# Attention tower on one core: two context chunks per batch in float16 parts, with ScalarE copying the context

## The diff under test

- Context chunks 4 and 5 of batches 1 to 14 are made from float16 parts: ScalarE copies the exponentials to float16 (the high part), VectorE subtracts that from the float32 exponentials (the low part), and TensorE adds three float16 terms (high x high, low features x high, high features x low) to the bank. In the next turn chunks 6 and 7 come ahead of 4 and 5; the normed features' float16 parts (`hl`) have two places in turn so that they last until then.
- ScalarE instead of VectorE copies the finished context; its two squares and VectorE's turn are put in another order.
- In the opening the first batch of the second pair gets a place in spare PSUM (`ps_bc`) and its hidden rows are made straight after those of the first pair; the filler matmuls (`keep_awake`) after the first two steps go.
- Batch 12's output goes the way of the batches before it (split, turned by DMA, added) rather than through transposes on TensorE. The gather of wide rows for batch 14 is issued after the transposition of that turn.

```diff
...
+import itertools
 import math
...
 LAYER_SCALE = W_SCALE * H_SCALE
+SPLIT_CHUNKS = (4, 5)
+FIRST_SPLIT = 1
 WI_SCALE = 64.0
...
         h3_end = at("h3_end", [P, T], F32, 24 * T)
+        probs_part = at("probs_part", [P, 2, 2, T], F16, 24 * T)
         rows_x = at("rows_x", [P, EXPANDED, PARTS * 2, NG, P], F16, 8 * T)
...
         y_t_end = xsq
-        hl = sb("hl", [P, NT, 2 * D], F16)
+        hl = sb("hl", [P, 2, NT, 2 * D], F16)
         hi_lo = sb("hi_lo", [P, 2, T], F16)
...
         ps_a = ctx.enter_context(nc.psum_tensor("ps_a", [P, HALF], F32))
-        ps_b = ctx.enter_context(nc.psum_tensor("ps_b", [P, HALF], F32))
-        ps_c = ctx.enter_context(nc.psum_tensor("ps_c", [P, HALF], F32))
+        ps_bc = ctx.enter_context(nc.psum_tensor("ps_bc", [P, T], F32))
+        ps_b, ps_c = ps_bc[:, 0:HALF], ps_bc[:, HALF:T]
...
+        def hidden_place(b):
+            if b < 2 * EXPANDED:
+                return (ps_s[:, 0, :], ps_s[:, 1, :], ps_bc[:, :], ps_s[:, 0, :])[b]
+            return ps_s[:, b % 2, :]
...
+        def in_parts(i, c):
+            return c in SPLIT_CHUNKS and not (isinstance(i, int) and (i < FIRST_SPLIT or i == B1))
...
                 sp.dma_start_transpose(hi_lo[:, q, :].rearrange("p (k t) -> p k t", t=P),
-                                       hl[:, :, :].rearrange("p k d -> p (k d)")).then_inc(s_hilo[q], 16)
+                                       hl[:, q, :, :].rearrange("p k d -> p (k d)")).then_inc(s_hilo[q], 16)
...
                     store(i - 4, q)
+                if has(-1):
+                    turned_y(i - 1)
                 if isinstance(i, int) and i == B2:
                     select_wide(1, B2)
-                if has(-1):
-                    turned_y(i - 1)
             pipeline(sp, turn, *MAIN_LOOP)
+            turned_out(B - 4)
             store(B - 4, Q2)
...
             def low_x(b, q):
-                low(n1, xn[:, q, :], hl[:, :, 0:D], hl[:, :, D:2 * D], b)
+                low(n1, xn[:, q, :], hl[:, q, :, 0:D], hl[:, q, :, D:2 * D], b)
...
             pipeline(pool, turn, *MAIN_LOOP)
+            add_low(B - 4)
             wait(pool, n2["cen"], B)
...
-            def hidden_expanded(u):
-                wait(pe, s_gelu, 2 * u)
+            def hidden_expanded(u, batches):
...
                 for t, (w_part, x_part, v) in enumerate(terms):
-                    for quad in range(QUADS):
-                        e, f = quad // 2, quad % 2
-                        m = pe.matmul(ps_s[:, e, f * HALF:(f + 1) * HALF], w_rows[rows(quad), w_part, v, :],
+                    for e, f in itertools.product(batches, range(2)):
+                        quad = 2 * e + f
+                        m = pe.matmul(hidden_place(2 * u + e)[:, f * HALF:(f + 1) * HALF], w_rows[rows(quad), w_part, v, :],
                                       rows_x[rows(quad), u, 2 * x_part + v, :, :].rearrange("p j f -> p (j f)"),
...
+                if u == 0:
+                    hidden_expanded(0, (0, 1))
+                    pe.wait_ge(s_gw_rows, 2)
+                    hidden_expanded(1, (0,))
                 if u == 1:
-                    project(1, 0)
+                    wait(pe, s_gelu, 1)
+                    hidden_expanded(1, (1,))
                 if u == EXPANDED:
-                    pe.wait_ge(s_gw_rows, 2)
                     pe.wait_ge(s_rows, 32)
                     pe.wait_ge(s_rows_pool, 32)
-                if u < EXPANDED:
-                    hidden_expanded(u)
-                elif u < STEPS:
+                if EXPANDED <= u < STEPS:
                     wait(pe, s_gelu, 2 * u)
...
                         m.then_inc(s_hid, 1)
-                if u == 0:
-                    keep_awake(4, ps_c[:, :])
                 if u >= 2:
                     for e in range(2):
-                        if u > 2 or e == 1:
-                            h_transposes(u, e)
+                        h_transposes(u, e)
                 if u == STEPS:
...
                     for e in range(2):
-                        if u > 1 or e == 1:
-                            project(u, e)
-                if u == 1:
-                    h_transposes(2, 0)
-                    keep_awake(2, ps_c[:, :])
+                        project(u, e)
...
+            LATE = (6, 7) + SPLIT_CHUNKS
...
                         wait(pe, s_ctx, i)
+                    last = c == (NT - 1 if isinstance(i, int) and i == 0 else LATE[-1])
+                    if in_parts(i, c):
+                        context_in_parts(i, q, c, last)
+                        continue
                     wait(pe, s_exp, 8 * i + c + 1)
...
                         m = pe.matmul(ps_o[f * D:(f + 1) * D, :], xn[:, q, c * D:(c + 1) * D],
-                                      probs[:, c, f * HALF:(f + 1) * HALF], start=(c == 0), stop=(c == NT - 1))
+                                      probs[:, c, f * HALF:(f + 1) * HALF], start=(c == 0), stop=last)
                     m.then_inc(s_pv, 1)
+            def context_in_parts(i, q, c, last):
+                place = SPLIT_CHUNKS.index(c)
+                wait(pe, s_p_lo[place], i - FIRST_SPLIT + 1)
+                for n, (x_part, p_part) in enumerate(((0, 0), (1, 0), (0, 1))):
+                    for f in range(2):
+                        m = pe.matmul(ps_o[f * D:(f + 1) * D, :], hl[:, q, c, x_part * D:(x_part + 1) * D],
+                                      probs_part[:, place, p_part, f * HALF:(f + 1) * HALF],
+                                      start=False, stop=(last and n == 2))
+                m.then_inc(s_pv, 1)
             def ctx_transposes(b):
+                if isinstance(b, int) and b == 0:
+                    pe.wait_ge(s_h, B)
                 wait(pe, s_ctx, b + 1)
-                wait(pe, s_out if isinstance(b, int) and b == B1 else s_y, b - 2)
+                wait(pe, s_y, b - 2)
                 for j in range(NT // 2):
...
                     return
-                context(i - 1, 1 - q, (4, 5))
+                late = LATE if i == 2 else tuple(sorted(LATE))
+                context(i - 1, 1 - q, late[0:2])
                 scores(i, q, 0)
-                context(i - 1, 1 - q, (6, 7))
+                context(i - 1, 1 - q, late[2:4])
                 if i == 2:
...
                     scores(i, q, 3)
-                if isinstance(i, int) and i == B1:
-                    y_transposes(B - 4, ps_c)
                 if has(-2):
...
                         wait(act, s_w2, b - 3)
-                        act.activation(probs[:, b % 4, :], ps_s[:, e, :], ACT.Gelu, bias=ln_b_sb[:, :])\
+                        act.activation(probs[:, b % 4, :], hidden_place(b), ACT.Gelu, bias=ln_b_sb[:, :])\
                            .then_inc(s_gelu, 1)
...
                     wait(act, s_score, 8 * i + c + 1)
-                    wait(act, s_pv, 8 * (i - 1) + c + 1)
+                    wait(act, s_pv, 8 * (i - 1) + (c + 1 if c < NT // 2 else NT))
                     act.activation(probs[:, c, :], ps_s[:, c % 2, :], ACT.Exp, scale=float(D) ** -0.5,
...
+            def ctx_out(b):
+                wait(act, s_pv, 8 * (b + 1))
+                wait(act, s_ctxt, b)
+                act.activation(ctx_t[:, :], ps_o[:, :], ACT.Identity).then_inc(s_ctx, 1)
+            def probs_high(i, n):
+                c = SPLIT_CHUNKS[n]
+                wait(act, s_exp, 8 * i + c + 1)
+                act.activation(probs_part[:, n, 0, :], probs[:, c, :], ACT.Identity).then_inc(s_p_hi[n], 1)
...
                 wait(act, s_wo, b + 1)
-                if isinstance(b, int) and b >= B3:
-                    wait(act, s_ytt, b - B3 + 1)
+                if isinstance(b, int) and b > B3:
+                    wait(act, s_ytt, b - B3)
                 else:
...
                     exps(i, q, 0)
-                if has(2) and not begun:
-                    square(n1, xsq, i + 2)
+                if has(-1):
+                    ctx_out(i - 1)
                 if has(-2):
...
                     exps(i, q, 1)
+                if has(2) and not begun:
+                    square(n1, xsq, i + 2)
                 if has(-1):
...
                     exps(i, q, 2)
+                if has(0) and in_parts(i, SPLIT_CHUNKS[0]):
+                    probs_high(i, 0)
                 if has(-3):
...
                     exps(i, q, 3)
+                if has(0) and in_parts(i, SPLIT_CHUNKS[1]):
+                    probs_high(i, 1)
                 if has(-2):
...
+            ctx_out(B1)
             inner_relus(B2)
...
             experts_to_table(0)
+            experts_to_table(CHUNK)
...
                 if u == 1:
-                    experts_to_table(CHUNK)
                     wait(dve, s_w2, 2)
...
             def norm_x(b, q):
+                wait(dve, s_pv, 8 * (b - 1))
                 norm(0, n1, b, xn[:, q, :])
-                if not isinstance(b, int) or b >= 1:
-                    dve.wait_ge(s_hilo[1 - q], (b - 1 - (1 - q)) * 8 + 16)
```

(32 more changed lines are left out.)

## What the kernel has to compute

```python
def _L0_attn_ref(inputs):
    d_k = jnp.asarray(inputs.shape[-1], dtype=inputs.dtype)
    scores = jnp.einsum('bnd,bmd->bnm', inputs, inputs) / jnp.sqrt(d_k)
    weights = jax.nn.softmax(scores, axis=-1)
    context = jnp.einsum('bnm,bmd->bnd', weights, inputs)
    return context
...
h = _L0_tok_ref(x, L0_tok_W1, ...)          # features @ W1, layer norm, gelu, @ W2
h = h + _L0_attn_ref(_layernorm(h, axis=-1))
h = h + _L0_ffn_ref(_layernorm(h, axis=-1), ...)  # Wi, two layers with the batch's routed expert, Wo
return h
```

## Baseline

| | |
|---|---|
| time, median of 3 | 340.6 us (340.39 to 340.77) |
| the profiled execution: its own time / its span | 340.0 us / 337.8 us |
| TensorE matmul busy | 329.6 us, 98% |
| VectorE busy | 266.3 us, 79% |
| ScalarE busy | 254.5 us, 75% |
| GpSimd busy | 155.2 us, 46% |
| exponential of one chunk, 128x1024 (ScalarE) | 1035 ns mean, 128 of them |
| copy of the context, 128x512 (VectorE) | 0.68 us, one a turn |
| granted TensorE clock, mean | 0.999 |

### One profiled run, no edit

How to read it: one execution, slowest core, us unless ns; L and a number is a source line. 1 busy time by engine, 2 the same in 40 slices (tenths; PEclk the granted TensorE clock), 3 DMA queues, 4 the chain that set the end, 5 groups by cost and what they waited for, 6 DMA issues and landing times.

```text
span 337.8 us, 7329 instructions
## 1 busy us (share of the span) xinstructions
PE 329.6 (98%) x2136; PEld 137.7 (41%) x2136; DVE 266.3 (79%) x471; ACT 254.5 (75%) x496; POOL 155.2 (46%) x163
## 2 busy tenths in 40 slices
PE   6999999999999999999999999999999999999995
PEld 2333432333444344444434344444343434343553
DVE  6989898776777888888888887978788887846553
ACT  1579876677877878787979788787878787777772
POOL 6303320364554556555664647273736374614210
PEclk9999999999999999999999999999999999999999
DMA  4600420235335436353535344445443444534403
GB/s 106 227 17 1 82 45 2 40 84 95 96 65 125 96 83 135 81 116 86 124 93 115 87 112 106 109 93 125 93 112 87 114 100 119 123 108 111 99 0 93
DMA packets 76490, 31.29 MB, mean 93 GB/s; under 512 B 65766, under 2 KB 74216, under 8 KB 76344
## 3 DMA queue, kind: packets, MB, share of 16 engines
q1 hardware_dynamic: 74420, 28.36, 36.2%
q0 software_dynamic: 320, 2.38, 2.0%
q10 hardware_dynamic: 1732, 0.33, 0.4%
HBM read 2.68 MB, written 4.46 MB: 21 GB/s over the span
## 4 chain that ended last, share of the span: by engine, by line
PE 89%; DVE 3%; issue 2%; ACT 2%; SPq 2%; DMA 1%; DVEq 0%; ACTq 0%
PE ps_o L707 32%; PE ps_s L623 25%; PE ps_a L735 3%; PE ps_c L770 3%; PE ps_c L715 3%; PE ps_c L587 2%; PE ps_a L753 2%; PE ps_a L756 2%; PE ps_b L756 2%; PE ps_b L753 2%; PE ps_b L754 2%; PE ps_a L754 2%; PE ps_o L632 2%; PE ps_a L632 1%; ACT probs L947 1%
## 5 line engine op out<-in xcount | busy, mean ns | idle before, releaser
L967 ACT ACTIVATE probs<-ps_s 128x1024 f32<-128x1024 f32 x128 | 130.4, 1035 | 10.8 <-PE ps_s L623 8.3
L707 PE MATMUL ps_o<-probs,xn 128*64 128x512 f32 x512 | 118.0, 599 | 0.0
L623 PE MATMUL ps_s<-lo_hi,hi_lo 64*128 64x512 f16 x256 | 76.7, 378 | 0.0
L623 PE MATMUL ps_s<-hi_lo,lo_hi 64*128 64x512 f16 x256 | 75.8, 378 | 0.0
L527 POOL TENSOR_TENSOR lnstat<-lnstat,minus_half 128x8 f32<-128x8 f32 x31 | 60.6, 1956 | 2.4
L707 PEld LDWEIGHTS ps_o<-probs,xn 128*64 128x64 f32 x512 | 33.5, 136 | 66.7 <-issue 59.5
L1289 DVE SCALAR_TENSOR_TENSOR h_lo<-h,h_hi 128x512 f16<-128x512 f32 x56 | 48.4, 864 | 5.8
L533 POOL TENSOR_TENSOR hl<-xn,hl 128x512 f16<-128x512 f32 x16 | 18.5, 1158 | 67.1 <-DVE hl L1265 67.1
L623 PE MATMUL ps_s<-hi_lo 64*128 64x512 f16 x128 | 48.1, 376 | 0.0
L623 PE MATMUL ps_s<-lo_hi 64*128 64x512 f16 x128 | 48.1, 376 | 0.0
L1284 DVE TENSOR_SCALAR h_hi<-h 128x512 f16<-128x512 f32 x56 | 29.9, 534 | 15.8 <-ACT h L990 15.8
(11 more groups left out here) (213 smaller groups left out, 592.6 us busy)
## 6 DMA issues: line engine op xcount, KB each, us to landing
wsel<-table SPq DMA_DIRECT2D x56, 129.0 KB, 2.0
lo_hi<-hi_lo SPq DMA_DIRECT2D x32, 128.0 KB, 2.3
out_h<-y_out SPq DMA_DIRECT2D x15, 256.0 KB, 2.6
stage<-in_experts POOLq DMA_DIRECT2D x1, 2064.0 KB, 7.8
wide<-stage SPq DMA_DIRECT2D x8, 129.0 KB, 2.0
hi_lo<-hl SPq DMA_TRANSPOSE x16, 3.1
yn_t<-hl SPq DMA_TRANSPOSE x15, 3.1
y_turned<-y_part SPq DMA_TRANSPOSE x12, 3.1
```

Source lines behind the costliest of these rows:

```text
L623: m = pe.matmul(ps_s[:, c % 2, f * HALF:(f + 1) * HALF], keys[f][:, c * P:(c + 1) * P], queries[f][:, f * HALF:(f + 1) * HALF], start=(n = ...
L707: m = pe.matmul(ps_o[f * D:(f + 1) * D, :], xn[:, q, c * D:(c + 1) * D], probs[:, c, f * HALF:(f + 1) * HALF], start=(c == 0), stop=(c == ...
L967: act.activation(probs[:, c, :], ps_s[:, c % 2, :], ACT.Exp, scale=float(D) ** -0.5, accum_out=denom[:, q, c:c + 1]).then_inc(s_exp, 1)
```

## Timing with the edit

Slower: a run takes 2.0% more time than it did.

| | before | after |
|---|---|---|
| time, median | 340.55 us (340.25 to 342.17) | 347.39 us (346.71 to 347.80) |
| ratio to before | | 1.0196 (1.0179 to 1.0213) |
| the profiled execution: own time / span | 340.0 / 337.8 us | 346.71 / 344.0 us |
| TensorE busy | 329.6 us, 98% | 325.9 us, 95% |
| VectorE busy | 266.3 us, 79% | 291.7 us, 85% |

A forecast was written before the change was run, and what follows sets the result against it. The prediction took TensorE, busy 98% of the span, to set the time: 340.6 - 6.2 (chunks) + 1.2 (stalls) - 0.7 (opening) - 0.3 (end) = 334.6 us, range 331.5 to 338.8.

The forecast's parts named there:

- TensorE sets the time, and the parts save 0.22 us a chunk, 6.2 us in all: Context chunks, batches 1 to 14: float16 parts take 0.68 us against 0.90 in f32; 28 chunks take 6.2 us off TensorE.
- ScalarE keeps up: Each turn: ScalarE's added copies, about 2.7 us, can fill its waits of 1.35 and 1.95 us, beside TensorE's path.
- VectorE's slack falls to about 2 us a turn: Each turn: two subtractions less one copy add 1.7 us to VectorE, 79% busy, leaving about 2 us of slack.
- 1.2 us taken back for stalls: Over the turns: 1.2 us of the saving is lost to stalls from ScalarE and VectorE together.
- The low part comes late and TensorE waits: Second chunk, 14 turns: ScalarE or VectorE limits, TensorE waits 0.65 us each, 9.1 in all, giving 342.5 us; slower had 0.10.
- 0.7 us in the opening: Opening: filler matmuls go and the second pair starts earlier, but ScalarE's Gelus follow closely; 0.7 us counted as saved.
- 0.3 us at the end: End: 0.66 us of transposes leave TensorE, of which 0.3 us is counted as saved.

## Afterwards

### Why the prediction was wrong

The main causes of the measured loss (347.39 against 340.55 us) are two, and both lie beside TensorE's matmuls, whose saving came nearly as forecast. First, the gather of the wide rows was moved behind the transposition of the normed rows: the rows of batch 14 then come late, TensorE stands still for 4.78 us at the end and works at a lower clock for a while after it. With that one move undone the kernel took 342.92 us, some 4 us less, and the wait was 1.14 us; in the profiled runs 2.1 us of this are the earlier rows and 1.5 the clock. With that one move alone the kernel before took 342.48 us, 2.2 us more than without, and the wait was 2.49 us. Second, VectorE has almost no time left in a turn, so the 0.42 us that TensorE could save in each turn is not had: the turns ran at 17.17 us three times and then at 17.79, against 17.59 to 17.77 before. With the first of VectorE's two subtractions cut to an eighth of its columns, and the gather still late, the turns were back at 17.17 us (one took 17.41) and the kernel took 339.96, by its interval the time of the kernel before.

Point by point:

- "TensorE sets the time, and the parts save 0.22 us a chunk, 6.2 us in all." The price was nearly right: 0.70 us in parts against 0.89 in f32, 0.19 us less, 0.42 us less in the three turns that TensorE set. What failed is the step from there to the sum: the saving counts only in turns that TensorE sets, and it set three of the twelve full turns.
- "ScalarE keeps up", with two more copies of exponentials and the context copy in a turn. Right: its waits ahead of the squares and of the output bias, 1.95 and 1.35 us, became work; what it waited for in their place was VectorE, 1.3 to 1.6 us a turn ahead of the other squares.
- "VectorE's slack falls to about 2 us a turn." This is the step that failed in the turns. The amount of added work was right (two subtractions of 1.22 us less one copy of 0.68: some 1.7 us). The slack was mis-sized: it was taken from the busy share, 79% of 17.6 us, which leaves 3.7 us. But that share is one of the whole span; in the turns VectorE was busy 84% (14.80 of 17.70 us), and what it waited for on other engines came to 16.5 us in 7.7 turns, 2.1 us a turn. 2.1 less 1.7 is the 0.4 us that the trace shows after the change. So the term "1.2 us taken back for stalls" was mis-sized: the nine turns from 142.85 us on alone took 160.0 us, 5.5 us more than nine turns of 17.17.
- "The low part comes late and TensorE waits." The forecast's strongest way to the other side named ScalarE or VectorE as a possible limit and gave 342.5 us, by a wait for the low part of 0.65 us in 14 turns. VectorE did become the limit, but the profile lists a wait of TensorE for the low part only once, 0.3 us; VectorE's lateness reached it in other ways. The largest that is listed is 2.5 us in 11 waits for ScalarE's exponentials, which are gone in both runs with a subtraction cut; the rest of the 5.5 us stands in no listed wait.
- The gather was taken for free: no term of the sum held it, and this is the step that failed at the end. Undoing it gave back some 4 us, cutting the first subtraction some 7, part of that by a shorter wait at the end; the two losses meet there and do not add up separately. The move takes five microseconds of issues from a place where SyncE had time (in the kernel after it issues nothing from 292.9 to 297.1 us) to a place in front of the row selection and the output transposition. GpSimd makes the normed rows of batch 14 only after the output of batch 11 has been turned and added: it adds at 312.71 us, SyncE issues the rows' transposition at 318.51, and TensorE goes on at 321.85.
- "0.7 us in the opening." TensorE was 0.98 us earlier at the first context transposes; two turns later it was 0.30 us behind, with waits of up to 0.7 us, the longest for the weights that VectorE splits behind its new subtractions. So the term brought nothing that lasted. "0.3 us at the end", for the transposes of batch 12's output, can't be told apart from the wait there.

A theory of mine fell as well. The chain of waits after the change is a ring through SyncE and GpSimd (transposition of the normed rows, row selection, transposition of the output, addition, norm, low part) that closes at 17.68 us, and I took it for the limit of the turns. With the output's transposition issued ahead of the row selection, which takes the selection out of the ring, the turns rose to 18.27 us; with VectorE's first subtraction behind the split of the output, which shortened GpSimd's low part from 2.07 to 1.27 us, they stayed at 17.76. Only VectorE time bought anything: with the second subtraction cut to an eighth and GpSimd's operation still at 2.07 us, the turns fell to 17.36. Of the 0.62 us by which a turn misses TensorE's 17.17, VectorE's time is thus 0.43. The other 0.19 is the ring: in that run TensorE still waits for the normed rows in four of the eight turns, 1.3 us in all, and with the first subtraction cut instead, which also shortens GpSimd's operation, the turns are at 17.17 and these waits are gone.

What stays open: the kernel with both causes taken away was not run, so how much of the forecast 6.0 us would then come is not measured. The way of batch 12's output and the new opening were not undone by themselves, and the subtractions were shortened by leaving work out, not by making it cheaper. Nor was it tried which order of VectorE's operations would meet GpSimd least.

### What to carry to other kernels

Take the slack of an engine from what it waits for on others (here 2.1 us a turn), not from one minus its busy share over the span (here 3.7); beside a first engine that is full at 98%, the second had 2.1 of 17.7 us to spare here. Before moving an issue on a queue that runs in order, list what stands behind it and follow that to the end of the program: an issue that fell into idle time can delay a chain over several engines, and the last pass, which has no next turn to hide it, pays the whole. When a gain per turn appears only in the first turns, look for the engine whose lead is being used up, and test it by cutting its work, since the chain of waits can name a loop that is only second, as it did here.

### What the runs showed of the hardware

- Where a VectorE operation and GpSimd's low part of the normed rows met here, one or the other paid. With VectorE's subtraction first, GpSimd's took 2.07 us and VectorE's next operation 1.38 instead of 0.42; with the split of the output first, GpSimd's took 1.27 us and the second operation of the split 1.53 instead of 0.69. Changing the order moved the loss and left the turn within 0.03 us.
- Issuing transfers is work of its own: four row selections, whose row number SyncE loads first, occupied its queue for about 5.6 us by the chain of waits, about half of it the loads and half the issues, for transfers that land 2.0 us after issue.
- After a stop of 4.78 us TensorE's granted clock was lower, 0.78 on average from 318 to 325 us. From the first matmul after the stop to the end of the span it took 22.2 us, against 20.7 with the gather put back, where the stop was 1.14 us and the clock stayed at 1.00. After a stop of 3.07 us, in the run with the first subtraction cut, the clock was 0.72 from 314 to 320 us and the rest again took 22.2 us; after one of 2.49 us, in the kernel before with the gather moved, it stayed at 1.00.
